# Scans and products over two states at a time in three groups of a state-space layer, beside indirect DMAs

## The chip, the cores and the metric

One core of one Trainium2 chip. The metric is the device time of one execution in microseconds; 494 us or so in what follows. Its engines are TensorE (PE), VectorE (DVE), ScalarE (ACT), GpSimd (POOL) and SyncE (SP, which here only issues DMAs); they run their own instruction streams and wait for each other by semaphores.

## The reference

The input x (2 x 512 tokens, 256 features) is normalised to xn, and the output is x + mamba(xn) + moe(xn), all in float32.

```
xz = xn @ in_proj.T ; x, z = split(xz)            # 512 channels each
x  = silu(conv4(x) + conv_b)
dt, Bm, Cm = split(x @ x_proj.T)                   # rank 128, 16 states, 16 states
dt = softplus(dt @ dt_proj.T + 2 * dt_proj_b)
h[l] = exp(dt[l] * A) * h[l-1] + dt[l] * Bm[l] * x[l]   # for each channel and state
y  = (sum over states of h * Cm + x * D) * z ; mamba = y @ out_proj.T
probs = softmax(xn @ gate.T) ; top 8 of 64 experts for each token
moe = sum over its 8 of prob * (silu(xn @ g_e.T) * (xn @ u_e.T)) @ w2_e.T
```

## The kernel before

**The state-space part.** Channels lie on partitions, time along the row. There are G = 8 groups (2 batches x 4 blocks of 128 channels), numbered 0 to 7, each with NS = 16 states of 512 columns. For each state `decay` (L764, ScalarE) writes dA = exp(dt * A), a "spread" writes dbu = dtu * B (`spread_u`, L573 on VectorE, L336 on GpSimd), `scan` (L579, VectorE) runs the recurrence from dA and dbu into the PSUM bank H, and `times_c` (L585, VectorE) multiplies H by C into a buffer of SBUF. TensorE adds these buffers into the bank Y_ACC with an identity matrix (`sum_states`, L981). `finish_group` (L592) adds x * D, multiplies by z. dA and dbu have two buffers of 512 columns each. C and B of all states lie as rows of bc, [128, 16, 2, 512].

**The experts.** 1024 x 8 rows of tokens are scattered to 128 tiles of 128 rows in HBM, an expert's rows together, by 64 indirect DMAs on GpSimd (L331), after the place is zeroed. Then the tiles go in pairs: TensorE transposes (`fetch`), multiplies (`gate_up`, `down`), ScalarE copies (`take_x`, `take_y`) and takes tanh, VectorE makes the gated product (`hidden`), SyncE loads weights and tokens and stores results (`load_w`, `load_x`, `store_y`). At the end 64 indirect DMAs on GpSimd (L379), eight for each output tile t of 128 tokens, gather each token's eight rows back into `rows[t % 4]`; `combine` (L1089) adds them on TensorE with diagonal matrices of the weights c8, which ScalarE makes in two sets of eight (L872), and `project_out` (L1098) adds the state-space part's output. ScalarE copies OUT[t] to SBUF (`output`), SyncE stores it. The last tile is added up on VectorE (L709).

**How the two are laid beside each other.** Group 0 runs on VectorE alone, spreads included (`pair0`, L610, called at L624 to L632), while GpSimd issues the scatters; `hc_first` gives 16 buffers for its products. Groups 1 to 5 run in the expert stage (`light`, `heavy`), spreads and pair sums then on GpSimd, and dA for most states in a PSUM bank. Groups 6 and 7 (G2, G3) again run on VectorE alone (L687 to L701), with a ring `hc_end` of eight buffers, while GpSimd issues the gathers. All orders are written by hand; each engine works through its own stream in order, so an instruction that waits holds back all behind it. GpSimd's first `spread_u` of group 1 is behind the last scatter; its first gather is behind the last pair sum and waits for the last stores (L369 to L371), and those stand behind TensorE's last `down` (L1085), ScalarE's `take_y` (L849) and SyncE's `store_y`. A gather for t >= 4 also waits for `combine` of tile t - 4 (L377). In groups 6 and 7 TensorE follows the states s = 0 to 31 (L1106 to L1125): sum of state s, then a quarter of `combine(s // 4 - 2)`, and by the table PROJ some projections.

**Semaphores that the steps use.** scan_ok, hc_ok, dA_ok, dbv_ok (VectorE's spreads) count states, acc_ok counts states summed, cb_ok combined rows, cb_out output tiles copied, g_ld a tile's gathers landed.

Of the kernel before, what the change touches and what calls it, by code (L numbers as in the profile page):

```python
# [53 lines left out]
def program(nc, x, w_in, par, w_x, w_dt, w_out, w_gate, w_moe, out, bc_dram, slot_x, slot_y):  # L54
    with ExitStack() as ctx:
# [85 lines left out]
        hc_first = whole + [wdt[:], xg[:, 0].rearrange("p j d -> p (j d)"), xg[:, 1].rearrange("p j d -> p (j d)"),  # L141
                            wx[:].rearrange("p t n -> p (t n)")[:, 0:L]] + [
            f[:].rearrange("p t e -> p (t e)") for f in (mask, prob, key)] + [hp[:], hc[:, 0], hc[:, 1]]
        hc_end = [hc[:, 0], hc[:, 1], xg[:, 0].rearrange("p j d -> p (j d)"), xg[:, 1].rearrange("p j d -> p (j d)")] + [
            f[:].rearrange("p t e -> p (t e)") for f in (prob, mask, key)] + [whole[4]]
# [166 lines left out]
        def _(pool):  # L312
# [71 lines left out]
        def _(dve):  # L384
# [188 lines left out]
            def spread_u(g, n, j):  # L573

                dve.wait_ge(scan_ok, g * NS + n + C - 1)
                nc.vector.tensor_tensor(dbu[:, j], at(dtu, g), bc[:, bass.ds(n, 1), 0].rearrange("p a l -> p (a l)"),  # L576
                                        ALU.mult).then_inc(dbv_ok, 1)

# [581 lines left out]
```

## Time and profile before

| | |
|---|---|
| runs of the kernel before | 493.36, 495.04, 497.84 us; median 495.04 |
| the profiled execution's own time | 494.29 us |
| its span in the profile | 492.5 us |
| mean granted TensorE clock in it | 0.914 of full speed |

The profile is one execution; its rows are times in microseconds from the start of the span. An engine's busy time is that of its instructions; waits and the issuing of plain DMAs don't count. An indirect DMA on GpSimd is an instruction that writes descriptors, so it counts, and its transfer goes on after it ends. "idle before <-X" names what released an instruction that waited. Consecutive VectorE instructions can overlap in the rows by up to 0.1 us, since one starts while the one before drains.

### The profile page before, as it was taken

How to read it: one execution, taken by the hardware profiler on the slowest of the kernel's cores; microseconds unless marked ns; L12 is line 12 of the kernel's file. 1: busy time of each engine (PE TensorE's matmuls, PEld its weight loads, DVE VectorE, ACT ScalarE, POOL GpSimd, SP SyncE). 2: the span in 40 equal slices, each digit the busy share in tenths (PEclk: the TensorE clock that was granted, in tenths of full speed). 3: DMA queues.
4: the chain of work that ended last, by engine and by line, in shares of the span. 5: the costliest groups of instructions: out<-in, count | busy, mean ns of one | idle time of the engine just before them, and what ended most of it. 6: DMA issues, size and time to landing. Idle time of an engine off the chain costs nothing.

```text
span 492.5 us, 8721 instructions
## 1 busy us (share of the span) xinstructions
PE 409.6 (83%) x2094; PEld 297.0 (60%) x2094; DVE 430.8 (87%) x647; ACT 248.6 (50%) x469; POOL 324.0 (66%) x281
## 2 busy tenths in 40 slices
PE   1986989018849999999999998899989949878996
PEld 1732434002228888888888886788969725546654
DVE  5297999989996998999899997999898889999994
ACT  1245179132335656566566665566647522455560
POOL 2000578777766788878866655788878647777772
PEclk9997899655568999999999999999989979998998
DMA  8999389922234999999999997989998743333432
GB/s 276 426 426 428 132 290 402 405 92 107 106 140 130 371 349 368 366 338 348 398 360 313 369 354 288 336 291 349 393 340 301 253 160 97 107 115 101 127 107 85
DMA packets 50809, 132.29 MB, mean 269 GB/s; under 512 B 7104, under 2 KB 11200, under 8 KB 48736
## 3 DMA queue, kind: packets, MB, share of 16 engines
q1 hardware_dynamic: 44640, 115.21, 64.0%
q0 software_dynamic: 6144, 16.79, 10.4%
q8 instruction: 11, 0.18, 0.1%
q14 instruction: 14, 0.11, 0.1%
HBM read 88.39 MB, written 43.58 MB: 268 GB/s over the span
## 4 chain that ended last, share of the span: by engine, by line
POOL 33%; issue 16%; DMA 15%; PE 14%; DVE 11%; SPq 7%; ACT 2%; POOLq 1%; DVEq 1%; ACTq 0%
POOL slot_x L331 14%; DMA slot_y<-x_sb 8%; POOL xw L379 7%; PE bank L1016 6%; DMA slot_x<-bc 6%; DVE bank L583 5%; PE bank L1027 4%; SPq L238 4%; POOL dt_sb L379 3%; POOL dtu L379 3%; POOL dbu L339 3%; DVE hc L589 3%; POOL hp L349 2%; PE bank L1003 2%; PE bank L1043 1%
## 5 line engine op out<-in xcount | busy, mean ns | idle before, releaser
L339 POOL TENSOR_TENSOR dbu<-dtu,bc 128x512 f32 x80 | 102.8, 1287 | 57.7 <-DVE bank L583 48.6
L331 POOL DMA_INDIRECT slot_x<-x_sb,slot x64 | 67.7, 1058 | 69.4 <-DMA slot_x<-bc 50.2
L583 DVE TENSOR_TENSOR_SCAN bank<-dA,dbu 128x512 f32<-128x512 f32 x68 | 91.9, 1352 | 10.7 <-PE bank L1027 1.7
L768 ACT ACTIVATE dA<-dt_sb,a_neg 128x512 f32<-128x512 f32 (+1 forms) x68 | 49.3, 726 | 67.9 <-DVE bank L583 67.8
L583 DVE TENSOR_TENSOR_SCAN bank<-bank,dbu 128x512 f32<-128x512 f32 x60 | 73.7, 1229 | 5.3
L1016 PE MATMUL bank<-x_sb,wring 128*128 128x128 f32 x528 | 66.5, 280 | 0.9 <-DMA wring<-w_moe 0.9
L589 DVE TENSOR_TENSOR hc<-bank,bc 128x512 f32<-128x512 f32 x90 | 61.7, 686 | 4.6 <-POOL hp L349 3.0
L1016 PEld LDWEIGHTS bank<-x_sb,wring 128*128 128x128 f32 x528 | 63.3, 196 | 1.8 <-issue 1.0
L1016 PE MATMUL bank<-x_sb,xw 128*128 128x128 f32 x512 | 63.0, 276 | 0.1
L1016 PEld LDWEIGHTS bank<-x_sb,xw 128*128 128x128 f32 x512 | 60.2, 193 | 0.3 <-DMA xw<-w_moe 0.3
L768 ACT ACTIVATE bank<-dt_sb,a_neg 128x512 f32 x60 | 41.6, 694 | 33.0 <-DVE bank L583 32.8
L794 ACT COPY x_sb<-bank 128x512 f32<-128x512 f32 x66 | 38.6, 585 | 34.7 <-DMA slot_y<-x_sb 26.5
L379 POOL DMA_INDIRECT xw<-slot_y,slot_r x32 | 33.5, 1046 | 15.0 <-issue 9.4
L1027 PE MATMUL bank<-wring,wdt 128*128 128x256 f32 x136 | 36.9, 394 | 7.5 <-ACT x_sb L794 7.0
L782 ACT COPY x_sb<-bank 128x512 f32<-128x512 f32 x64 | 37.8, 591 | 7.0 <-PE bank L1003 6.1
L986 PE MATMUL bank<-wring,ident 128*128 128x512 f32 x20 | 16.7, 927 | 25.6 <-DVE wring L589 25.6
L788 ACT ACTIVATE th<-bank 128x256 f32<-128x256 f32 x65 | 25.1, 387 | 24.9 <-PE bank L1016 24.8
L1027 PE MATMUL bank<-xw,wdt 128*128 128x256 f32 x128 | 33.9, 387 | 1.4 <-ACT x_sb L794 0.7
L349 POOL TENSOR_TENSOR mask<-hc 128x512 f32<-128x512 f32 x21 | 31.3, 1491 | 5.2 <-DVE hc L589 4.0
L606 DVE SCALAR_TENSOR_TENSOR wdt<-gt,bank 128x256 f32<-128x256 f32 x65 | 27.4, 421 | 6.8
L576 DVE TENSOR_TENSOR dbu<-dtu,bc 128x512 f32<-128x512 f32 x48 | 32.7, 682 | 0.5 <-DVEq L570 0.5
L603 DVE SCALAR_TENSOR_TENSOR gt<-th,bank 128x256 f32<-128x256 f32 x65 | 26.5, 407 | 5.7 <-ACT th L788 5.6
(169 smaller groups left out, 730.9 us busy)
## 6 DMA issues: line engine op xcount, KB each, us to landing
xw<-w_moe SPq DMA_DIRECT2D x64, 384.0 KB, 5.1
wring<-w_moe SPq DMA_DIRECT2D x64, 384.0 KB, 5.1
slot_y<-x_sb SPq DMA_DIRECT2D x66, 256.0 KB, 5.3
slot_x<-bc SPq DMA_DIRECT2D x16, 1024.0 KB, 21.9
bc<-bc_dram SPq DMA_DIRECT2D x8, 1024.0 KB, 15.9
xg<-slot_x SPq DMA_DIRECT2D x16, 512.0 KB, 5.8
xw<-slot_x SPq DMA_DIRECT2D x16, 512.0 KB, 5.8
x_sb<-x SPq DMA_DIRECT2D x2, 512.0 KB, 3.9
```

What stands on the lines that cost most here:

```text
L331: pool.indirect_dma_start(slot_x, bass.IndirectOffsetOnAxis(ap=slot[:, t * K + k:t * K + k + 1], axis=0), x_sb[:, t, :], None).then_inc(sc ...
L339: nc.gpsimd.tensor_tensor(dbu[:, j], at(dtu, g), bc[:, bass.ds(n, 1), 0].rearrange("p a l -> p (a l)"), ALU.mult).then_inc(dbu_ok, 1)
L349: nc.gpsimd.tensor_tensor(hps[j], hc[:, 0], hc[:, 1], ALU.add).then_inc(hp_ok, 1)
L379: pool.indirect_dma_start(rows[t % 4][:, k, :], None, slot_y, bass.IndirectOffsetOnAxis(ap=slot_r[:, t * K + k:t * K + k + 1], axis=0)).th ...
L576: nc.vector.tensor_tensor(dbu[:, j], at(dtu, g), bc[:, bass.ds(n, 1), 0].rearrange("p a l -> p (a l)"), ALU.mult).then_inc(dbv_ok, 1)
L583: nc.vector.tensor_tensor_scan(H[:], dA[:, j] if fall is None else fall, dbu[:, j], 0.0, ALU.mult, ALU.add).then_inc(scan_ok, 1)
L589: nc.vector.tensor_tensor(ring[n % len(ring)] if ring else hc[:, j], H[:], bc[:, bass.ds(n, 1), 1].rearrange("p a l -> p (a l)"), ALU.mult ...
L768: nc.scalar.activation(dA[:, j] if fall is None else fall, at(dt_sb, g), ACT.Exp, scale=a_neg[:, bass.ds(g, 1), bass.ds(n, 1)].rearrange(" ...
L782: nc.scalar.copy(xTs[:, i].rearrange("p b d -> p (b d)"), XT[:]).then_inc(xc_ok, 1)
L794: nc.scalar.copy(ysb[:, i].rearrange("p b d -> p (b d)"), YT[:]).then_inc(yc_ok, 1)
L1016: mm = nc.tensor.matmul(GU[1 - i % 2][:, (2 * half + j) * P:(2 * half + j + 1) * P], w_buf[w][:, k * 2 * P + half * P:k * 2 * P + (half + ...
L1027: mm = nc.tensor.matmul(YT[:, j * DM:(j + 1) * DM], hh[:, 2 * (i % 2) + j], w_buf[(2 * i + 4) % 8 + j][:, WGU:], start=True, stop=True)
```

## The change

In groups 0, 6 and 7 the states go in pairs. dA and dbu become two buffers of 2 x 512 columns (dA2, dbu2). `spread_two` multiplies dtu, repeated, by the B rows of two states in one instruction; `scan_two` runs one scan over 1024 columns into the banks 2 and 3, where the first dA column of the second state is 0 (set once), so that the second state starts afresh; `times_two` makes both products into one buffer of 1024 columns. `decay_two` is two instructions on ScalarE, the second one column shorter. Groups 1 to 5 keep their form.

The buffers for 1024-column products need neighbours in memory: prob, mask, key and hp become one tensor, wdt and wx another, and the banks one PSUM tensor. Output tiles t and t + 4 share a bank, half each; so more projections come ahead of the loop over states, and ScalarE's copy of tile t is two tiles later. There are three sets of weight matrices instead of two. TensorE's last `down` stands before the last sum of GpSimd's pairs. On ScalarE `decay_two(G2, 1)` comes before the last two `take_y`, and a wait for all products of group 0 before its expert stage. The z projection of group 5 goes last and to bank 7. The scratch for descriptors of software DMAs is set to 8192 bytes.

```diff
-        prob = sb("prob", [P, NT, E])
-        mask = sb("mask", [P, NT, E])
-        key = sb("key", [P, NT, E])
-        dA = sb("dA", [P, 2, L])
-        dbu = sb("dbu", [P, 2, L])
+        pmk = sb("pmk", [P, 4, L])
+        dA2 = sb("dA2", [P, 2, 2, L])
+        dbu2 = sb("dbu2", [P, 2, 2, L])
         hc = sb("hc", [P, 2, L])
-        wx = sb("wx", [P, DT, R + 3 * 2 * NS])
+        wdx = sb("wdx", [P, DI + DT * (R + 3 * 2 * NS)])
...
-        PS = [ctx.enter_context(nc.psum_tensor(f"bank{i}", [P, 512], F32)) for i in range(8)]
+        banks = ctx.enter_context(nc.psum_tensor("banks", [P, 8, 512], F32))
+        PS = [banks[:, i] for i in range(8)]
+        prob, mask, key = [pmk[:, i].rearrange("p (t e) -> p t e", t=NT) for i in range(3)]
+        hp = pmk[:, 3]
+        dA = dA2[:, :, 0]
+        dbu = dbu2[:, 0]
...
-        diag = w_all[:, 0:2 * K * P].rearrange("p (k q) -> p k q", k=2 * K)
+        diag = w_all.rearrange("p (k q) -> p k q", k=3 * K)
...
+        first_pairs = [w_all[:, 2 * i * L:2 * (i + 1) * L] for i in range(3)] + [
+            wdx[:, 0:2 * L], xg_f, pmk_f[:, 0:2 * L], pmk_f[:, 2 * L:4 * L], hc_f]
+        end_pairs = [hc_f, xg_f, pmk_f[:, 0:2 * L], pmk_f[:, 2 * L:4 * L]]
+        hc_first, hc_end = [[f[:, j * L:(j + 1) * L] for f in r for j in range(2)] for r in (first_pairs, end_pairs)]
...
-        OUT = [PS[i][:, 0:DM] for i in (4, 5, 6, 7, 1, 2, 4, 5)]
+        H2 = banks[:, 2:4]
+        OUT = [PS[4 + t % 4][:, t // 4 * DM:(t // 4 + 1) * DM] for t in range(NT)]
...
-        Z_BANK = [PS[i] for i in (0, 1, 2, 3, 1, 2, 4, 5)]
-        PROJ = {9: (4, 0), 11: (4, 1), 13: (5, 0), 15: (5, 1), 17: (6, 0), 19: (6, 1), 21: (7, 0), 23: (7, 1),
-                25: (6, 2), 27: (7, 2), 29: (4, 2), 30: (5, 2)}
+        Z_BANK = [PS[i] for i in (0, 1, 2, 3, 1, 7, 4, 5)]
+        PROJ = {25: (4, 2), 27: (5, 2), 29: (6, 2), 31: (7, 2)}
...
+            nc.gpsimd.memset(dA2[:, :, 1, 0:1], 0.0).then_inc(consts, 1)
...
-            def pair0(g, q, count, ring, after=None):
-
-                for j in range(2):
-                    n = 2 * q + j
-                    if n % PART == 0 and g and (n >= RING or g == G3):
-                        dve.wait_ge(acc_ok, g * NS + n - RING + PART + C)
-                    dve.wait_ge(dbv_ok, count + n + 1)
-                    scan(g, n, j)
-                    if j == 0 or after is None:
-                        spread_u(g, n + 1, 1 - j)
-                    elif len(after):
-                        spread_u(after[0], 0, 0)
-                    times_c(g, n, j, ring)
-
-            for q in range(NS // 4):
-                dve.wait_ge(bc_ld[q], 32)
-                if q == 0:
-                    spread_u(0, 0, 0)
-                    pair0(0, 0, 0, hc_first)
-                else:
-                    pair0(0, 2 * q - 1, 0, hc_first)
-                    pair0(0, 2 * q, 0, hc_first)
-            pair0(0, QG - 1, 0, hc_first, ())
+            def spread_two(g, p):
+
+                dve.wait_ge(scan_ok, g * NS + 2 * p - 2 + C)
+                nc.vector.tensor_tensor(dbu2[:, p % 2], dtu[:, g:g + 1].broadcast_to([P, 2, L]), bc[:, 2 * p:2 * p + 2, 0],
+                                        ALU.mult).then_inc(dbv_ok, 2)
+
+            def scan_two(g, p, count):
+
+                dve.wait_ge(dA_ok, g * NS + 2 * p + 2)
+                dve.wait_ge(dbv_ok, count + 2 * p + 2)
+                dve.wait_ge(hc_ok, g * NS + 2 * p + C)
+                nc.vector.tensor_tensor_scan(H2.rearrange("p a l -> p (a l)"), dA2[:, p % 2].rearrange("p a l -> p (a l)"),
+                                             dbu2[:, p % 2].rearrange("p a l -> p (a l)"), 0.0, ALU.mult, ALU.add).then_inc(scan_ok, 2)
+
+            def times_two(g, p, ring):
+
+                dve.wait_ge(scan_ok, g * NS + 2 * p + 2 + C)
+                if p % 2 == 0 and g and (2 * p >= RING or g == G3):
+                    dve.wait_ge(acc_ok, g * NS + 2 * p - RING + PART + C)
+                nc.vector.tensor_tensor(ring[p % len(ring)].rearrange("p (a l) -> p a l", a=2), H2, bc[:, 2 * p:2 * p + 2, 1],
+                                        ALU.mult).then_inc(hc_ok, 2)
+
+            dve.wait_ge(bc_ld[0], 32)
+            spread_two(0, 0)
+            for p in range(QG):
+                scan_two(0, p, 0)
+                if p < QG - 1:
+                    if p % 2:
+                        dve.wait_ge(bc_ld[(p + 1) // 2], 32)
+                    spread_two(0, p + 1)
+                times_two(0, p, first_pairs)
...
-            spread_u(G2, 0, 0)
-            dve.wait_ge(hp_ok, (G2 - G1) * QG + 1)
-            dve.wait_ge(t_ok, PAIRS)
-            dve.wait_ge(ye_ok, PAIRS + 2 + C)
-            pair0(G2, 0, NS, hc_end)
-            finish_group(G2 - 1)
-            for q in range(1, QG - 1):
-                pair0(G2, q, NS, hc_end)
-            pair0(G2, QG - 1, NS, hc_end, (G3,))
-            pair0(G3, 0, 2 * NS, hc_end)
-            finish_group(G2)
-            for q in range(1, QG - 1):
-                pair0(G3, q, 2 * NS, hc_end)
-            pair0(G3, QG - 1, 2 * NS, hc_end, ())
+            spread_two(G2, 0)
+            for g in (G2, G3):
+                for p in range(QG):
+                    scan_two(g, p, (1 + g - G2) * NS)
+                    if p < QG - 1:
+                        spread_two(g, p + 1)
+                    elif g == G2:
+                        spread_two(G3, 0)
+                    if g == G2 and p == 0:
+                        dve.wait_ge(hp_ok, (G2 - G1) * QG + 1)
+                    if g == G2 and p == 1:
+                        dve.wait_ge(t_ok, PAIRS)
+                    times_two(g, p, end_pairs)
+                    if p == 1:
+                        finish_group(g - 1)
             finish_group(G3)
...
-            for n in range(NS):
-                decay(0, n, n % 2)
-                if 11 <= n < 15:
-                    keep_z(n - 7)
+            def decay_two(g, p):
+
+                for j in range(2):
+                    nc.scalar.activation(dA2[:, p % 2, j, j:], dt_sb[:, g, j:], ACT.Exp,
+                                         scale=a_neg[:, g, 2 * p + j:2 * p + j + 1]).then_inc(dA_ok, 1)
+
+            for p in range(QG):
+                act.wait_ge(scan_ok, max(2 * p - 2, 0) + C)
+                decay_two(0, p)
+                if p == 5:
+                    keep_z(4)
+                    keep_z(5)
+                if p == 6:
+                    keep_z(6)
+                    keep_z(7)
...
+            act.wait_ge(hc_ok, NS + C)
...
-            decay(G2, 1, 1)
+            nc.scalar.activation(dA2[:, 0, 1, 1:], dt_sb[:, G2, 1:], ACT.Exp, scale=a_neg[:, G2, 1:2]).then_inc(dA_ok, 1)
             tanh(PAIRS, 0)
...
+            decay_two(G2, 1)
...
-            with act.Fori(1, NS // 4 + 1) as q:
-                for j in range(2):
-                    decay(G2, 2 * q + j, j)
+
+            def weights(t, ks):
+                for k in ks:
+                    if t >= 3:
+                        act.wait_ge(cb_ok, (t - 2) * K + k + 1)
+                    nc.scalar.activation(diag[:, t % 3 * K + k], ident[:], ACT.Copy, scale=c8[:, t, k:k + 1]).then_inc(dg_ok, 1)
 
             def output(t):
                 nc.scalar.copy(x_sb[:, t], OUT[t]).then_inc(cb_out, 1)
 
-            for t in range(NT - 1):
-                for i in range(4):
-                    s = 4 * (t + 2) + i + 2
-                    if s < 2 * NS:
-                        decay(G2 + s // NS, s % NS, s % 2)
-                    if i == 1 and 1 <= t <= 4:
-                        act.wait_ge(cb_ok, t * K + K)
-                        output(t - 1)
-                    for k in (2 * i, 2 * i + 1):
-                        if t:
-                            act.wait_ge(cb_ok, (t - 1) * K + k + 1)
-                        nc.scalar.activation(diag[:, t % 2 * K + k], ident[:], ACT.Copy, scale=c8[:, t, k:k + 1]).then_inc(dg_ok, 1)
+            for j in range(2 * QG + 1):
+                if j < 2 * QG - 2:
+                    act.wait_ge(scan_ok, G2 * NS + 2 * j + 2 + C)
+                    decay_two(G2 + (j + 2) // QG, (j + 2) % QG)
+                if j >= 3:
+                    weights((j - 3) // 2, range((j - 3) % 2 * 4, (j - 3) % 2 * 4 + 4))
+                if j >= 8 and j % 2 == 0:
+                    t = (j - 8) // 2
+                    if t < 4:
+                        act.wait_ge(cb_ok, (t + 1) * K + K)
+                        output(t)
...
+            down(PAIRS // 4, 1)
             sum_quad((G2 - G1) * (NS // 4) - 1)
-            down(PAIRS // 4, 1)
...
-                    nc.tensor.matmul(OUT[t], ident[:], x_sb[:, t], start=False, stop=False)
+                    if t >= 4:
+                        pe.wait_ge(cb_out, t - 3)
+                    nc.tensor.matmul(OUT[t], ident[:], x_sb[:, t], start=False, stop=False, skip_group_check=True)
...
-                    nc.tensor.matmul(OUT[t], diag[:, t % 2 * K + k], rows[t % 4][:, k], start=False,
-                                     stop=(k == K - 1 and t < 4)).then_inc(cb_ok, 1)
+                    nc.tensor.matmul(OUT[t], diag[:, t % 3 * K + k], rows[t % 4][:, k], start=False,
+                                     stop=(k == K - 1 and t < 4), skip_group_check=True).then_inc(cb_ok, 1)
...
+            for t in range(2):
+                for k in range(DT):
+                    project_out(t, k)
             for n in range(NS // 2):
                 sum_states(G2, n, hc_end, PART if n % PART == PART - 1 else 0)
-                if n == 6:
+                if n == 2:
                     pe.wait_ge(yc_ok, PAIRS + 2 + C)
+                if n == 4:
+                    pe.wait_ge(yz_ok, DT + 2)
                 for k in (n % 2 * 2, n % 2 * 2 + 1):
-                    project_out(n // 2, k)
+                    if n < 4:
+                        project_out(2 + n // 2, k)
+                    else:
+                        project_out(n, k % 2)
...
-                    if k == 0:
-                        if t >= 6:
-                            pe.wait_ge(cb_out, t - 5)
-                        else:
-                            pe.wait_ge(row_ok[t - 4], NS + 1)
+                    pe.wait_ge(cb_out, t - 3)
...
-    nc = bacc.Bacc("TRN2", target_bir_lowering=False, num_devices=1)
+    nc = bacc.Bacc("TRN2", target_bir_lowering=False, num_devices=1, dynamic_dma_scratch_size=8192)
```

## Rows read from the trace of the kernel before

**Rows 1.** The page, part 1: busy time, share of the span and instructions of each engine.
```profile
PE 409.6 (83%) x2094; PEld 297.0 (60%) x2094; DVE 430.8 (87%) x647; ACT 248.6 (50%) x469; POOL 324.0 (66%) x281
```
**Rows 2.** The page, part 4: the chain that ended last, its shares by line.
```profile
POOL slot_x L331 14%; DMA slot_y<-x_sb 8%; POOL xw L379 7%; PE bank L1016 6%; DMA slot_x<-bc 6%; DVE bank L583 5%; PE bank L1027 4%; SPq L238 4%; POOL dt_sb L379 3%; POOL dtu L379 3%; POOL dbu L339 3%; DVE hc L589 3%; POOL hp L349 2%; PE bank L1003 2%; PE bank L1043 1%
```
**Rows 3.** The same chain in order of time: start, us, what.
```profile
53.95 1.40 POOL slot_x L331
...
139.92 2.44 DMA slot_x<-x_sb,slot
142.38 3.48 DMA xg<-slot_x
145.99 1.11 PE bank L1003 x4
...
400.33 1.29 POOL xw L379
...
482.92 2.78 DMA dtu<-slot_y,slot_r
```
**Rows 4.** Timeline, group 0: start, us, engine, line, operation, count [idle before <-releaser].
```profile
105.05 1.33 ACT L768 ACTIVATE dA<-dt_sb,a_neg 128x512 f32<-128x512 f32 x2
105.86 1.23 DVE L583 TENSOR_TENSOR_SCAN bank<-dA,dbu 128x512 f32<-128x512 f32 x1 [1.06 <-ACT dA L768]
106.00 1.86 POOL L331 DMA_INDIRECT slot_x<-x_sb,slot  x1 [0.31 <-issue]
107.00 0.68 DVE L576 TENSOR_TENSOR dbu<-dtu,bc 128x512 f32<-128x512 f32 x1
...
108.16 0.96 POOL L331 DMA_INDIRECT slot_x<-x_sb,slot  x1 [0.30 <-issue]
...
109.43 0.96 POOL L331 DMA_INDIRECT slot_x<-x_sb,slot  x1 [0.30 <-issue]
109.54 0.67 DVE L576 TENSOR_TENSOR dbu<-dtu,bc 128x512 f32<-128x512 f32 x1
...
110.94 1.23 DVE L583 TENSOR_TENSOR_SCAN bank<-dA,dbu 128x512 f32<-128x512 f32 x1
```
**Rows 5.** Timeline, scatters beside products of 1024 columns, 55 to 74 us.
```profile
55.63 1.21 DVE L489 TENSOR_TENSOR xg<-key,k 128x1024 f32<-128x1024 f32 x1
...
55.65 2.04 POOL L331 DMA_INDIRECT slot_x<-x_sb,slot  x1 [0.30 <-issue]
58.00 0.96 POOL L331 DMA_INDIRECT slot_x<-x_sb,slot  x1 [0.30 <-issue]
...
73.43 1.26 DVE L489 TENSOR_TENSOR xg<-key,k 128x1024 f32<-128x1024 f32 x1
73.44 0.96 POOL L331 DMA_INDIRECT slot_x<-x_sb,slot  x1 [0.31 <-issue]
```
**Rows 6.** Timeline, the last copies of the experts' results and the first gathers.
```profile
393.67 0.59 ACT L794 COPY x_sb<-bank 128x512 f32<-128x512 f32 x1 [0.39 <-PE bank L1027]
...
396.88 0.59 ACT L794 COPY x_sb<-bank 128x512 f32<-128x512 f32 x1 [2.62 <-PE bank L1027]
...
404.41 0.67 DVE L576 TENSOR_TENSOR dbu<-dtu,bc 128x512 f32<-128x512 f32 x1
404.49 1.42 POOL L379 DMA_INDIRECT xw<-slot_y,slot_r  x1 [0.30 <-issue]
...
406.21 1.58 POOL L379 DMA_INDIRECT xw<-slot_y,slot_r  x1 [0.30 <-issue]
406.95 0.68 DVE L576 TENSOR_TENSOR dbu<-dtu,bc 128x512 f32<-128x512 f32 x1
```
**Rows 7.** Timeline, the end: last product, last gathers, last tile.
```profile
479.40 0.69 DVE L589 TENSOR_TENSOR wring<-bank,bc 128x512 f32<-128x512 f32 x1
...
481.67 0.95 POOL L379 DMA_INDIRECT dtu<-slot_y,slot_r  x1 [0.30 <-issue]
...
485.80 4.13 DVE L709 SCALAR_TENSOR_TENSOR x_sb<-dtu,c,x_sb 128x256 f32<-128x256 f32 x8 [2.95 <-DMA dtu<-slot_y,slot_r]
```

More of the change, by code:

```diff
@@ L116, in program @@
         gt = sb("gt", [P, 2 * INTER])
-        hp = sb("hp", [P, L])
-        PS = [ctx.enter_context(nc.psum_tensor(f"bank{i}", [P, 512], F32)) for i in range(8)]
+        banks = ctx.enter_context(nc.psum_tensor("banks", [P, 8, 512], F32))
[4 more added lines that the diff above has]
+        dbu = dbu2[:, 0]
+        wdt = wdx[:, 0:DI]
+        wx = wdx[:, DI:].rearrange("p (t n) -> p t n", t=DT)
         xT = xw[:, 0].rearrange("p (k t) -> p k t", k=KD)
@@ L137, in program @@
         w_all = wring[:].rearrange("p a b -> p (a b)")
-        diag = w_all[:, 0:2 * K * P].rearrange("p (k q) -> p k q", k=2 * K)
+        diag = w_all.rearrange("p (k q) -> p k q", k=3 * K)
         whole = [w_all[:, i * L:(i + 1) * L] for i in range(6)]
         sp_e = [dA[:, 0], dA[:, 1]] + whole
[L141 to L145, printed above, removed]
+        xg_f = xg[:].rearrange("p a j d -> p (a j d)")
+        hc_f = hc[:].rearrange("p a l -> p (a l)")
+        pmk_f = pmk[:].rearrange("p a l -> p (a l)")
+        first_pairs = [w_all[:, 2 * i * L:2 * (i + 1) * L] for i in range(3)] + [
+            wdx[:, 0:2 * L], xg_f, pmk_f[:, 0:2 * L], pmk_f[:, 2 * L:4 * L], hc_f]
+        end_pairs = [hc_f, xg_f, pmk_f[:, 0:2 * L], pmk_f[:, 2 * L:4 * L]]
+        hc_first, hc_end = [[f[:, j * L:(j + 1) * L] for f in r for j in range(2)] for r in (first_pairs, end_pairs)]
         u_g = u[:].rearrange("p b d l -> p (b d) l")
@@ L203, in program @@
         bc_v = bc_dram.rearrange("(c n) l -> c n l", c=2)
-        CONSTS = 6
+        CONSTS = 7
         RT_SUB, RT_PROB, RT_MAX, RT_REP, RT_MASK = 2, 5, 5 + NT, 5 + 2 * NT, 6 + 2 * NT
@@ L319, in _ @@
                            allow_small_or_imprecise_dtypes=True).then_inc(consts, 1)
-            pool.wait_ge(consts, 4)
+            nc.gpsimd.memset(dA2[:, :, 1, 0:1], 0.0).then_inc(consts, 1)
+            pool.wait_ge(consts, 5)
             nc.gpsimd.affine_select(out=ident[:], in_=ones[:], compare_op=ALU.is_equal, fill=0.0, base=0,
@@ L571, in _ @@
             dve.sem_inc(y_out, 1)
[L573 to L577, printed above, removed]
             def scan(g, n, j, fall=None):
@@ L583, in scan, with times_c @@
                 nc.vector.tensor_tensor_scan(H[:], dA[:, j] if fall is None else fall, dbu[:, j], 0.0, ALU.mult, ALU.add).then_inc(scan_ok, 1)
-            def times_c(g, n, j, ring=None):
+            def times_c(g, n, j):
                 s = g * NS + n
                 dve.wait_ge(scan_ok, s + C + 1)
-                nc.vector.tensor_tensor(ring[n % len(ring)] if ring else hc[:, j], H[:], bc[:, bass.ds(n, 1), 1].rearrange("p a l -> p (a l)"),
+                nc.vector.tensor_tensor(hc[:, j], H[:], bc[:, bass.ds(n, 1), 1].rearrange("p a l -> p (a l)"),
                                         ALU.mult).then_inc(hc_ok, 1)
@@ L954, in project_z @@
                     pe.wait_ge(split, 2)
-                if 4 <= g < 6:
-                    pe.wait_ge(z_ok, g - 2)
+                if g == 4:
+                    pe.wait_ge(z_ok, 2)
+                if g == 5:
+                    pe.wait_ge(dt_max, G)
                 if g >= 6:
@@ L963, in project_z @@
                     mm.then_inc(z_ps, 1)
-                if g == G - 1:
+                if g == 5:
                     mm.then_inc(z_ps, 4)
@@ L971, in _ @@
                 project_dt(4 + g)
-            for g in range(4, G):
+            for g in (4, 6, 7, 5):
                 project_z(g)
@@ L1094, in combine @@
                     pe.wait_ge(dg_ok, t * K + k + 1)
-                    nc.tensor.matmul(OUT[t], diag[:, t % 2 * K + k], rows[t % 4][:, k], start=False,
-                                     stop=(k == K - 1 and t < 4)).then_inc(cb_ok, 1)
+                    nc.tensor.matmul(OUT[t], diag[:, t % 3 * K + k], rows[t % 4][:, k], start=False,
+                                     stop=(k == K - 1 and t < 4), skip_group_check=True).then_inc(cb_ok, 1)
             def project_out(t, k):
                 b, c = t // (L // P), t % (L // P)
-                return nc.tensor.matmul(OUT[t], u[:, b, k, c * P:(c + 1) * P], wout[:, k], start=(k == 0),
-                                        stop=(k == DT - 1 and t >= 4))
+                return nc.tensor.matmul(OUT[t], u[:, b, k, c * P:(c + 1) * P], wout[:, k], start=(k == 0 and t < 4),
+                                        stop=(k == DT - 1 and t >= 4), skip_group_check=True)
             pe.wait_ge(ld_wout, 16)
```

1 line of the change is left out of this document (removed).

## Prediction, made before the changed kernel was run

> **What bounds the kernel now.** I read four views, from coarse to fine. First the page's busy shares [rows 1]: VectorE is the busiest engine (87%), TensorE 83%, GpSimd only 66%, so shares alone point at VectorE and at this change, which shortens VectorE's work. Then the chain that ended last [rows 2]: its largest piece is GpSimd's 64 scatters (L331, 14% of the span), and the 64 gathers (L379, 7 + 3 + 3%) come with them. The chain in order of time [rows 3] shows where: the scatters run from 53.95 to 139.92 without a break, the last lands 2.44 us later and releases the first load of gathered tokens (142.38, 3.48 us), and that releases TensorE's first transpose of the expert stage at 145.99. The gathers start at 400.33, the last is issued at 482.92, lands 2.78 us later, and the span ends at 492.5. So exactly in group 0 (104 to 144) and in groups 6 and 7 (397 to 480), where the change works, GpSimd's queue of indirect DMAs sets the end and VectorE runs beside it: VectorE's last product ends at 480.1, and then it waits for the gathers until 485.80 [rows 7]. The question is not what VectorE saves, but what its new instructions do to GpSimd.
>
> **How the two engines stand to each other.** The fine timeline answers that. An undisturbed indirect DMA takes 0.95 us and 0.30 us to the next, 1.25 us in all (481.67 to 482.92 in rows 7 and 3, no holding instruction beside them); a scatter needs about 1.27 (108.16 to 109.43 in rows 4). Others take longer, and always the same way: the one at 106.00 took 1.86 us, with a scan running from 105.86 and the next VectorE instruction starting at 107.00 [rows 4]; the one at 55.65 took 2.04 us, beside a 1024-column product of two SBUF tensors started at 55.63 and 1.21 us long [rows 5]; those at 404.49 and 406.21 took 1.42 and 1.58 us, until a spread ended (404.41 + 0.67) and until a scan gave way to a spread (406.95) [rows 6]. All fit one reading: some 0.11 us after its start an indirect DMA asks for something that a VectorE instruction with two SBUF inputs holds to its end (106.00 + 0.11 + the 0.90 lost = 107.01; 406.21 + 0.11 + 0.63 = 406.95). Scans (dA, dbu) and spreads (dtu, bc) are such instructions; the product with C reads a bank and bc and is not. Between two holding instructions one request gets through: that is the one at 109.43, granted at the scan-to-spread seam at 109.54 [rows 4]. The next request, 1.25 to 1.27 later, falls into the free product (open until the next scan, 1.40 after the seam, 110.94), and the one after that would come at 2.50 to 2.53 and finds the next seam at 2.54. Two requests per state of 2.54 us: today's scans fit GpSimd almost without loss.
>
> The Trainium skill states this as a rule ("SBUF — State Buffer", section "Who interferes with whom"): a VectorE instruction with two SBUF inputs contends with a GpSimd instruction that reads SBUF, and the later one waits for the whole instruction. The rows above agree. The same section infers that building descriptors needs only the write side and so is not touched by such products; by that alone nothing would be lost and the first rival below would hold. The 2.04 and 1.86 us speak against it.
>
> **The change part by part.**
>
> *VectorE, two states at a time.* Per pair of states one instruction goes for each of scan, spread and product. 512 more columns cost a two-SBUF product 1.21 - 0.67 = 0.54 us [rows 5, 6]. A 1024-column scan is not shown: it lies between 1.23 + 0.54 = 1.77 and 2 x 1.23 = 2.46 [rows 4]. Taking the same fixed part as the products have (0.67 - 0.54, some 0.14 us), it is 1.23 + 1.09 = 2.32, which I take. A pair now is 2 x 2.54 = 5.08; it becomes 2.54 + 1.09 + 0.54 + 0.54 = 4.71, 0.37 less. Over 8 pairs of group 0 that is 3 us, of which about 0.6 goes back because the first scan waits for two decays (ScalarE's pair of them ends at 106.4, rows 4); over the 16 pairs at the end 6 us. Neither lies on the path: at the end it only lengthens the wait for the gathers.
>
> *GpSimd in group 0.* New rhythm: scan holds 2.2 us, seam, spread holds 1.1, product is free; from the seam to the next scan 1.40 + 2 x 0.54 = 2.48 us, and seam to seam 4.71. Requests come at 0 (seam), 1.27 (free), 2.53, and then the scan holds everything until 4.71. Is the third let in? It comes 0.05 us after the scan's recorded start (0.02 for a gather). At 73.44 an indirect DMA asked at 73.55, 0.12 after the recorded start of a product of two SBUF tensors (73.43), and was let in without loss while that product took 1.26 instead of 1.21 us [rows 5]. So an instruction takes hold some 0.12 us after its recorded start, and the third request passes: I take three per pair, with two as the other bound. Today it is four per 5.08 us. Counting: 27 of the 64 scatters start from 106.00 on (26 of them 1.27 apart, 108.16 to 139.92), so that one is the 38th; the first seam is at 106.45 + 2.23 = 108.7 and takes the 38th, each seam takes three more, and the eighth at 141.7 takes the 59th; five more at 1.266 put the last request at 148.0, where it was at 140.0. That is +8.0 us. Everything behind it (landing, load, first transpose) follows; spreads of group 1 queue behind the scatters on GpSimd and wait as long, VectorE waits for them, and half a microsecond may come back because scans of group 1 no longer wait for group 0. So +7.5.
>
> *The hand-over to the gathers.* The last down projection no longer stands behind the sum of GpSimd's pair, but ScalarE now makes two decays (1.44 us) before the copy that this projection waits for; that copy moves from 393.67 to 394.7, and the last copy from 396.88 to about 396.5 [rows 6]. The gathers begin 0.4 us earlier, at 399.95.
>
> *GpSimd in groups 6 and 7.* VectorE's second pair starts at about 400.5. One request precedes it, then three per pair, one more perhaps at each of the two places where a group is finished. Fourteen seams (pairs 1 to 14) give 42, so the seam of the last pair, at 400.5 + 14 x 4.71 + 2 x 1.17 + 2.23 = 471.0, takes the 44th to 46th request. From there VectorE holds nothing, and 18 to 20 more at 1.25 end at 493.5 to 496. The last request was at 483.0. That is +10.5 to +13, I take +12. After it nothing changes: landing, eight accumulations (4.13 us), store [rows 7].
>
> *Costed at nothing.* Three weight sets, shared output banks, output copies two tiles later, other order of projections and of the z projections: ScalarE is busy half the time [rows 1], TensorE's work here is the same in sum and gets more time if the gathers come slower, and the copies need combines of tiles long landed. If gathers come late, TensorE's combine of a tile holds back sums, but the ring of four pairs asks for 8 tiles' rows only at pair 8, 16 at pair 10, 32 at pair 14, less than three per pair gives. The memset of the first dA column is at the start beside DMAs. The smaller scratch of the software DMA costs 0 if descriptors of a few DMAs fit (a gather lands within 2.8 us, so two or three are open), at most 1.5 us a gather if each waited for the one before.
>
> **Sum.** 494.29 (profiled execution; median of the runs 495.04, 0.15% above) + 7.5 + 12 = 513.8, say 514 us, 3.9% slower.
>
> **Rivals.**
> 1. *Only a short part of a long instruction holds GpSimd back.* Then scatters keep 1.27 and gathers run at 1.25: 399.95 + 63 x 1.25 + 0.3 = 479.0 for the last start instead of 482.92, and 490.4 us. For it: from 58 us on scatters ran undisturbed beside 1024-column products (0.96 us each, the first at 58.00, rows 5). Against it: their rhythms agree by chance there, and 55.65 lost 1.08 us. It decides as long as gathers follow each other within 1.31 us on the mean, today's value (82.6 / 63). Chance 0.16; it is the no-change case, shared between within 1% and just over it.
> 2. *The third request comes too late* (the scan takes hold at once). Two per pair in both places: the last scatter asks at 141.7 + 12 x 1.266 = 156.9 (+16.9), the gathers have 32 done at 471.0 and end at 511 (+28): 539 us. If this holds for the scatters alone (their spacing is the longer one), 523; for the gathers alone, 530. For it: the margin is under 0.1 us. Chance 0.24 in all.
> 3. *The delay is milder*: VectorE drifts, or GpSimd wins extra slots where VectorE waits, 500 to 507 us. Chance 0.12.
>
> The forecast (506 to 518) has 0.48. Range 499 to 532: it leaves out rival 1 and the worst form of rival 2. A measurement of this kernel tells about 1% from no change. Faster by over 1%: 0.07; within 1%: 0.10; slower: 0.83.
>
> **What the new profile would show.** Scans of 1024 columns near 2.3 us, pairs 4.7 apart; scatters in group 0 in a pattern of two undisturbed and one of 1.9 us or so (three per pair), TensorE's first transpose of the expert stage at about 153.5; gathers with the same pattern until VectorE's last product at about 479 of the new time, then some 18 at 1.25. I am wrong if indirect DMAs beside 1024-column scans take 0.96 us throughout, or if the expert stage itself changes its length, which nothing in the diff explains.

## The result, and the profile after

The changed kernel takes 513.73 us (median of 10 runs, 511.32 to 516.07) beside 496.71 us for the kernel before (10 runs): ratio 1.0345, 95% interval 1.0313 to 1.0377. The profiled execution took 512.82 us, its span is 510.9 us, 18.4 more than before.

The page's busy shares and, below them, its chain by line answer to [rows 1] and [rows 2]:

```profile
PE 404.3 (79%) x2094; PEld 299.9 (59%) x2094; DVE 425.0 (83%) x575; ACT 245.2 (48%) x469; POOL 342.9 (67%) x282
...
POOL slot_x L337 14%; DMA slot_y<-x_sb 6%; PE banks L1042 6%; DMA slot_x<-bc 5%; DVE banks L583 4%; SPq L243 4%; POOL pmk L355 4%; POOL xw L385 4%; PE banks L1053 4%; POOL dbu L345 3%; DVE hc L589 3%; DVE banks L621 2%; PE banks L1029 2%; SPq L266 1%; POOL dtu L385 1%
```

The gathers' share of the chain fell (L385), although they take longer. A chain takes one releaser at each step; at the gathers that also wait for a combine it turns off to TensorE and VectorE, while GpSimd's idle time there is the usual 0.30 us. The durations settle it, not the shares.

VectorE has 72 instructions and 5.8 us less; GpSimd has 18.9 us more, although its only new instruction is a small memset. The groups say where they are; first the two kinds of indirect DMA before, then the changed kernel (busy us, mean ns of one, idle before):

```profile
L331 POOL DMA_INDIRECT slot_x<-x_sb,slot x64 | 67.7, 1058 | 69.4 <-DMA slot_x<-bc 50.2
L379 POOL DMA_INDIRECT xw<-slot_y,slot_r x32 | 33.5, 1046 | 15.0 <-issue 9.4
```

```profile
L621 DVE TENSOR_TENSOR_SCAN banks<-dA,dbu 128x1024 f32<-128x1024 f32 x24 | 56.1, 2336 | 3.1 <-DVE dbu L613 0.4
L337 POOL DMA_INDIRECT slot_x<-x_sb,slot x64 | 75.4, 1178 | 71.3 <-DMA slot_x<-bc 49.8 <-issue 21.5
L385 POOL DMA_INDIRECT xw<-slot_y,slot_r x32 | 39.5, 1235 | 12.6 <-issue 9.1 <-DMA slot_y<-x_sb 3.1 <-PE banks L1121 0.3
```

The scatters are L337 now, the gathers L385 (half of them in the group shown). The timeline of group 0 shows one pair and the next:

```profile
109.18 0.96 POOL L337 DMA_INDIRECT slot_x<-x_sb,slot  x1 [0.30 <-issue]
...
110.45 0.96 POOL L337 DMA_INDIRECT slot_x<-x_sb,slot  x1 [0.30 <-issue]
110.49 2.30 DVE L621 TENSOR_TENSOR_SCAN banks<-dA,dbu 128x1024 f32<-128x1024 f32 x1
...
111.71 1.84 POOL L337 DMA_INDIRECT slot_x<-x_sb,slot  x1 [0.30 <-issue]
112.70 1.21 DVE L613 TENSOR_TENSOR dbu<-dtu,bc 128x1024 f32<-128x1024 f32 x1
113.83 1.21 DVE L629 TENSOR_TENSOR wring<-banks,bc 128x1024 f32<-128x1024 f32 x1
113.86 0.96 POOL L337 DMA_INDIRECT slot_x<-x_sb,slot  x1 [0.31 <-issue]
...
115.17 2.30 DVE L621 TENSOR_TENSOR_SCAN banks<-dA,dbu 128x1024 f32<-128x1024 f32 x1
```

By the prediction's reading a DMA asks 0.11 us after its start. The DMAs of 109.18 and 110.45 lose nothing; the one of 111.71 asks while the scan of 110.49 runs and gets in when the spread starts at 112.70: 111.71 + 0.11 + the 0.88 lost = 112.70. The DMA of 110.45 asks 0.07 us after the next scan's recorded start and still passes. That makes three DMAs per 4.68 us. Further on in the same stretch something new stands:

```profile
135.09 1.84 POOL L337 DMA_INDIRECT slot_x<-x_sb,slot  x1 [0.30 <-issue]
...
139.56 2.06 POOL L337 DMA_INDIRECT slot_x<-x_sb,slot  x1 [2.63 <-issue]
```

The 57th scatter starts 2.63 us after the 56th ended instead of 0.30, and nothing in the profile releases it. The chain in order of time then reads (answering to [rows 3]; start, us, what):

```profile
149.51 2.42 DMA slot_x<-x_sb,slot
151.95 3.56 DMA xg<-slot_x
155.63 1.11 PE banks L1029 x4
```

The first transpose of the expert stage is 9.64 us later than before. At the end, GpSimd's timeline (answering to [rows 6] and [rows 7]):

```profile
408.16 1.01 POOL L385 DMA_INDIRECT xw<-slot_y,slot_r  x1 [3.14 <-DMA slot_y<-x_sb]
...
424.72 0.94 POOL L385 DMA_INDIRECT xw<-slot_y,slot_r  x1 [0.30 <-issue]
425.97 1.87 POOL L385 DMA_INDIRECT xw<-slot_y,slot_r  x1 [0.30 <-issue]
428.14 0.95 POOL L385 DMA_INDIRECT xw<-slot_y,slot_r  x1 [0.30 <-issue]
429.39 0.95 POOL L385 DMA_INDIRECT xw<-slot_y,slot_r  x1 [0.30 <-issue]
430.65 1.86 POOL L385 DMA_INDIRECT xw<-slot_y,slot_r  x1 [0.30 <-issue]
...
478.60 1.87 POOL L385 DMA_INDIRECT xw<-slot_y,slot_r  x1 [0.30 <-issue]
480.77 0.95 POOL L385 DMA_INDIRECT xw<-slot_y,slot_r  x1 [0.30 <-issue]
...
501.21 0.95 POOL L385 DMA_INDIRECT dtu<-slot_y,slot_r  x1 [0.30 <-issue]
```

One long gather in three (one in four at the two places where a group is closed) until VectorE's last scan, then none but one: it takes 1.35 us (492.05), beside a product of two SBUF tensors (L597, 491.88 to 492.57). From the first to the last gather it is 93.05 us (408.16 to 501.21) instead of 82.59. VectorE is done with its products at 481.05 and, apart from closing group 7, waits for the last landing:

```profile
479.82 1.23 DVE L629 TENSOR_TENSOR pmk<-banks,bc 128x1024 f32<-128x1024 f32 x1
...
504.15 4.13 DVE L718 SCALAR_TENSOR_TENSOR x_sb<-dtu,c,x_sb 128x256 f32<-128x256 f32 x8 [11.58 <-DMA dtu<-slot_y,slot_r]
```

In sum, the 18.4 us are: +9.64 to the first transpose, -1.81 from there to the first gather (252.53 instead of 254.34), +10.46 over the gathers, +0.11 behind them.

### The profile page after: what moved, and what is told of

It is laid out like the page before. It is cut to its first block, busy times and chain, and to the rows that moved or that the text cites. A ratio compares the mean times of both kernels' runs of the same rounds, so it can differ in the third digit from the quotient of the medians.

```text
span 510.9 us, 8614 instructions
## 1 busy us (share of the span) xinstructions
PE 404.3 (79%) x2094; PEld 299.9 (59%) x2094; DVE 425.0 (83%) x575; ACT 245.2 (48%) x469; POOL 342.9 (67%) x282
## 4 chain that ended last, share of the span: by engine, by line
POOL 27%; issue 18%; PE 15%; DVE 15%; DMA 14%; SPq 8%; POOLq 1%; ACT 1%; DVEq 1%; ACTq 0%
POOL slot_x L337 14%; DMA slot_y<-x_sb 6%; PE banks L1042 6%; DMA slot_x<-bc 5%; DVE banks L583 4%; SPq L243 4%; POOL pmk L355 4%; POOL xw L385 4%; PE banks L1053 4%; POOL dbu L345 3%; DVE hc L589 3%; DVE banks L621 2%; PE banks L1029 2%; SPq L266 1%; POOL dtu L385 1%
## 5 line engine op out<-in xcount | busy, mean ns | idle before, releaser
L337 POOL DMA_INDIRECT slot_x<-x_sb,slot x64 | 75.4, 1178 | 71.3 <-DMA slot_x<-bc 49.8
L583 DVE TENSOR_TENSOR_SCAN banks<-banks,dbu 128x512 f32<-128x512 f32 x60 | 73.7, 1229 | 5.3
L1042 PE MATMUL banks<-x_sb,wring 128*128 128x128 f32 x528 | 67.6, 283 | 0.2 <-DMA wring<-w_moe 0.2
L1042 PEld LDWEIGHTS banks<-x_sb,wring 128*128 128x128 f32 x528 | 64.6, 199 | 0.8 <-issue 0.6
L1042 PE MATMUL banks<-x_sb,xw 128*128 128x128 f32 x512 | 62.5, 275 | 0.1
L777 ACT ACTIVATE banks<-dt_sb,a_neg 128x512 f32 x60 | 41.6, 693 | 41.2 <-DVE banks L583 40.8
L355 POOL TENSOR_TENSOR pmk<-hc 128x512 f32<-128x512 f32 x41 | 56.8, 1385 | 5.8 <-DVE hc L589 4.3
L1042 PEld LDWEIGHTS banks<-x_sb,xw 128*128 128x128 f32 x512 | 59.7, 192 | 0.3 <-issue 0.3
L589 DVE TENSOR_TENSOR hc<-banks,bc 128x512 f32<-128x512 f32 x80 | 55.0, 688 | 5.5 <-POOL pmk L355 4.6
L621 DVE TENSOR_TENSOR_SCAN banks<-dA,dbu 128x1024 f32<-128x1024 f32 x24 | 56.1, 2336 | 3.1 <-DVE dbu L613 0.4
L814 ACT COPY x_sb<-banks 128x512 f32<-128x512 f32 x66 | 38.5, 583 | 28.0 <-DMA slot_y<-x_sb 25.6
L385 POOL DMA_INDIRECT xw<-slot_y,slot_r x32 | 39.5, 1235 | 12.6 <-issue 9.1
L802 ACT COPY x_sb<-banks 128x512 f32<-128x512 f32 x64 | 37.8, 590 | 5.4 <-PE banks L1029 4.6
L606 DVE SCALAR_TENSOR_TENSOR wdx<-gt,banks 128x256 f32<-128x256 f32 x65 | 27.4, 421 | 6.8
```

The costliest lines, as they stand in the source:

```text
L337: pool.indirect_dma_start(slot_x, bass.IndirectOffsetOnAxis(ap=slot[:, t * K + k:t * K + k + 1], axis=0), x_sb[:, t, :], None).then_inc(sc ...
L355: nc.gpsimd.tensor_tensor(hps[j], hc[:, 0], hc[:, 1], ALU.add).then_inc(hp_ok, 1)
L385: pool.indirect_dma_start(rows[t % 4][:, k, :], None, slot_y, bass.IndirectOffsetOnAxis(ap=slot_r[:, t * K + k:t * K + k + 1], axis=0)).th ...
L583: nc.vector.tensor_tensor_scan(H[:], dA[:, j] if fall is None else fall, dbu[:, j], 0.0, ALU.mult, ALU.add).then_inc(scan_ok, 1)
L589: nc.vector.tensor_tensor(hc[:, j], H[:], bc[:, bass.ds(n, 1), 1].rearrange("p a l -> p (a l)"), ALU.mult).then_inc(hc_ok, 1)
L621: nc.vector.tensor_tensor_scan(H2.rearrange("p a l -> p (a l)"), dA2[:, p % 2].rearrange("p a l -> p (a l)"), dbu2[:, p % 2].rearrange("p ...
```

## The experiments

The theory: a VectorE instruction with both inputs in SBUF holds back an indirect DMA's request to its end, and a 1024-column scan holds too long for the requests' rhythm. Rivals: the price is in the other edits (shared banks, later copies, weight sets, scratch), or in the width as such. Ratios are to runs of the kernel before made beside each version.

**One part undone at a time.** `g0_single` takes group 0 back:

```diff
-            for p in range(QG):
-                scan_two(0, p, 0)
...
+            for q in range(NS // 4):
+                dve.wait_ge(bc_ld[q], 32)
...
+                    pair0(0, 2 * q - 1, 0, hc_first)
+                    pair0(0, 2 * q, 0, hc_first)
...
-                decay_two(0, p)
+                decay(0, n, n % 2)
```

> The changed kernel with group 0 back to one state at a time, groups 6 and 7 still in pairs. Holding theory: the last scatter starts near 140.3 instead of 149.5, everything behind shifts, 504 to 506 us. Rival (the 2.6 us stop of GpSimd's queue ahead of the 57th scatter comes from the smaller descriptor scratch): the stop stays here too, and the last scatter starts near 142.5, 506 to 508 us.

Measured: 505.32 us, ratio 1.0214 (1.0174 to 1.0253). The stop ahead of the 57th scatter stays, and the first transpose is at 149.59 instead of 155.63, 6.0 us earlier: so group 0's pairs cost some 6 us (7.1 if counted from the 34th scatter, which starts at 101.90 here and at 100.88 in the changed kernel). The rest of the 9.64, 3.6 us, has another source: 2.33 are the stop, 1.0 is there already at the 56th scatter (130.73, before 129.76), and the 57th takes 0.24 longer.

`end_single` takes groups 6 and 7 back, everything else stays:

```diff
-            for g in (G2, G3):
-                for p in range(QG):
-                    scan_two(g, p, (1 + g - G2) * NS)
...
+            for q in range(2, QG - 1):
+                pair0(G2, q, NS, hc_end)
...
-                    decay_two(G2 + (j + 2) // QG, (j + 2) % QG)
+                one(2 * j + 4)
...
+                one(2 * j + 5)
```

Here `one(s)` is a single `decay`.

> The changed kernel with groups 6 and 7 back to one state at a time (bank sharing, three weight sets and later copies kept), group 0 still in pairs. Holding theory: gathers follow at 1.27 instead of 1.48 us on the mean, the stretch from the first gather to the end is 92 us as in the kernel before instead of 102.7: 502 to 505 us. Rival (bank sharing, later copies or weight sets cost part of it): 507 us or more.

Measured: 501.55 us, ratio 1.0161 (1.0101 to 1.0220). The profiled execution goes from the first gather (405.34) to the last (488.17) in 82.83 us, as before (82.59); at most 0.2 us is left there for the rival of the other edits. The time is 0.45 us under the expected 502 to 505, with four runs from 499.51 to 506.71.

`both_single` is both edits together:

> The changed kernel with groups 0, 6 and 7 all back to one state at a time; bank sharing, three weight sets, later copies, the order at the hand-over and the scratch of 8192 bytes stay. If these other edits cost nothing but the stop at the 57th scatter: that of the kernel before with the small scratch, less up to a microsecond for the earlier hand-over, 494 to 498 us. Rival (the other edits have a price of their own): above 499 us.

Measured: 497.63 us, ratio 1.0025 (0.9989 to 1.0062). The two parts add up: 1.0345 - 1.0214 = 0.0131 for group 0 and 1.0345 - 1.0161 = 0.0184 for the end give 1.0030 for both undone, well within the intervals. The other edits together are not told from nothing. From the 17th to the 56th its scatters follow those of the kernel before within 0.03 us (the 56th: 129.78, before 129.76), and then:

```profile
129.78 0.97 POOL L337 DMA_INDIRECT slot_x<-x_sb,slot  x1 [0.30 <-issue]
133.38 0.98 POOL L337 DMA_INDIRECT slot_x<-x_sb,slot  x1 [2.63 <-issue]
```

The kernel before, with the scratch at its default size, has its 57th at once:

```profile
131.03 0.96 POOL L331 DMA_INDIRECT slot_x<-x_sb,slot  x1 [0.30 <-issue]
```

**The scratch alone**, `before_8k`:

```diff
-    nc = bacc.Bacc("TRN2", target_bir_lowering=False, num_devices=1)
+    nc = bacc.Bacc("TRN2", target_bir_lowering=False, num_devices=1, dynamic_dma_scratch_size=8192)
```

> The kernel before with only the descriptor scratch at 8192 bytes. If the scratch is free: 495 to 498 us, no stop in the scatters. If it causes the stop of 2.3 us ahead of the 57th scatter: the stop appears at the same place, the last scatter starts near 142.2, and the time is some 2.3 us (0.5%) longer.

Measured: 498.01 us, ratio 1.0052 (1.0024 to 1.0080), and the stop at the same place in the kernel before's timeline:

```profile
131.18 0.96 POOL L331 DMA_INDIRECT slot_x<-x_sb,slot  x1 [0.30 <-issue]
...
134.77 1.20 POOL L331 DMA_INDIRECT slot_x<-x_sb,slot  x1 [2.63 <-issue]
```

The scratch is the only edit, so the smaller scratch causes the stop. It is 2.33 us longer than the usual 0.30, and with the waits that follow the last eight scatters take 2.55 us longer (12.71 instead of 10.16 from the 56th to the last); the runs give 0.5% (0.24% to 0.80%).

**The hold taken away.** `in_place` keeps the pairs, but the spread writes into the two banks that the scan overwrites, so that the scan reads only dA from SBUF. The spread of a pair then has to stand behind the product of the pair before it, so VectorE's order is spread, scan, product:

```diff
-                nc.vector.tensor_tensor(dbu2[:, p % 2], dtu[:, g:g + 1].broadcast_to([P, 2, L]), bc[:, 2 * p:2 * p + 2, 0],
+                nc.vector.tensor_tensor(H2, dtu[:, g:g + 1].broadcast_to([P, 2, L]), bc[:, 2 * p:2 * p + 2, 0],
...
-                                             dbu2[:, p % 2].rearrange("p a l -> p (a l)"), 0.0, ALU.mult, ALU.add).then_inc(scan_ok, 2)
+                                             H2.rearrange("p a l -> p (a l)"), 0.0, ALU.mult, ALU.add).then_inc(scan_ok, 2)
```

> The changed kernel, but in groups 0, 6 and 7 the spread writes into the two banks that the scan then overwrites in place, so the scan has only one input in SBUF (dA); order spread, scan, product. If the 1024-column scan holds GpSimd back because both its inputs are in SBUF: no indirect DMA is held by a scan any more, at most one per pair by the 1.1 us spread; pairs take some 4.9 us on VectorE instead of 4.67, scatters and gathers follow each other at 1.25 to 1.30 us on the mean instead of 1.56, the last gather starts near 480 and the time is 490 to 496 us. Rival (the width of the instructions or the new order on TensorE and ScalarE costs the time, whatever the inputs): 511 to 515 us, indirect DMAs of 1.8 us remain.

Measured: 494.43 us, ratio 0.9983 (0.9962 to 1.0004): the width of the instructions as such costs nothing that the runs can tell. Its timeline, with scans as long as ever:

```profile
109.16 2.30 DVE L621 TENSOR_TENSOR_SCAN banks<-dA,banks 128x1024 f32<-128x1024 f32 x1
110.16 0.96 POOL L337 DMA_INDIRECT slot_x<-x_sb,slot  x1 [0.30 <-issue]
111.42 0.96 POOL L337 DMA_INDIRECT slot_x<-x_sb,slot  x1 [0.30 <-issue]
```

The DMA of 110.16 asks in the middle of the scan and loses nothing; that row, and not only the time, sets aside the order as the cause. A pair takes 5.13 us (112.91 to 118.04 between spreads; 4.9 were expected), 0.45 more than in the changed kernel: VectorE's round is slower and the kernel faster by 3.6% of the kernel before (1.0345 and 0.9983), some 18 us.

**The long scan cut in two**, `split_scan`:

```diff
-                nc.vector.tensor_tensor_scan(H2.rearrange("p a l -> p (a l)"), dA2[:, p % 2].rearrange("p a l -> p (a l)"),
-                                             dbu2[:, p % 2].rearrange("p a l -> p (a l)"), 0.0, ALU.mult, ALU.add).then_inc(scan_ok, 2)
+                for j in range(2):
+                    nc.vector.tensor_tensor_scan(H2[:, j], dA2[:, p % 2, j], dbu2[:, p % 2, j], 0.0, ALU.mult, ALU.add).then_inc(scan_ok, 1)
```

> The changed kernel with each scan over 1024 columns cut into two of 512 (spreads and products stay in pairs). Holding theory with its seams, from the offsets measured: a pair takes 4.74 us, and requests are let in at the seam of the two scans, not before the end of the spread, and once in the free product: still three per pair, 1.58 us apart on the mean, 511 to 516 us. Rival (it is the single long scan that costs the time): scatters and gathers go back to 1.27 to 1.35 us, 494 to 502 us.

Measured: 513.99 us (two runs), ratio 1.0372 (1.0315 to 1.0429), not told from the changed kernel.

```profile
117.36 0.96 POOL L337 DMA_INDIRECT slot_x<-x_sb,slot  x1 [0.30 <-issue]
...
117.49 2.40 DVE L622 TENSOR_TENSOR_SCAN banks<-dA,dbu 128x512 f32<-128x512 f32 x2
118.62 0.96 POOL L337 DMA_INDIRECT slot_x<-x_sb,slot  x1 [0.30 <-issue]
119.80 1.20 DVE L613 TENSOR_TENSOR dbu<-dtu,bc 128x1024 f32<-128x1024 f32 x1
119.89 1.94 POOL L337 DMA_INDIRECT slot_x<-x_sb,slot  x1 [0.30 <-issue]
...
122.14 0.96 POOL L337 DMA_INDIRECT slot_x<-x_sb,slot  x1 [0.30 <-issue]
```

One DMA asks at the seam of the two scans (118.62), one is held by the spread (119.89) until the product starts, and one asks when the product has ended, just ahead of the next scan, and passes (122.14, as 117.36 in the round before): still three in 4.77 us. What counts is not the longest instruction, but how many requests, 1.25 to 1.27 apart, find an opening in each round. One state at a time gives two per 2.54 us; shorter scans under paired spreads do not.

**A version to keep.** `in_place_12k` is `in_place` with half the dbu buffer, now unused, given to the scratch:

```diff
-        dbu2 = sb("dbu2", [P, 2, 2, L])
+        dbu2 = sb("dbu2", [P, 1, 2, L])
...
-    nc = bacc.Bacc("TRN2", target_bir_lowering=False, num_devices=1, dynamic_dma_scratch_size=8192)
+    nc = bacc.Bacc("TRN2", target_bir_lowering=False, num_devices=1, dynamic_dma_scratch_size=12288)
```

> in_place with the descriptor scratch at 12288 bytes. If the stop comes when the scratch is used up (8192 bytes: ahead of the 57th indirect DMA), it now comes ahead of the 85th or 86th, among the gathers, still on the path: the last scatter starts near 138.5, a gather waits 2.3 us more near 425, and the time stays at 493 to 495 us. If only a small scratch stops at all: no stop, 491 to 493 us.

Measured: 491.80 us, ratio 0.9922 (0.9893 to 0.9951); no stop anywhere in its 128 indirect DMAs. By its profile, from the first to the last gather it is 81.09 us instead of 82.59, and from the first transpose to the first gather 251.81 instead of 254.34. Run once more as `in_place_12k_again`:

> The same kernel as in_place_12k, beside end_banks on the same chip: 0.990 to 0.995 of the kernel before.

Measured: 492.32 us, ratio 0.9934 (0.9908 to 0.9960). `best` changes ScalarE's order:

```diff
-            decay_two(G2, 1)
             for j in range(2):
                 take_y(PAIRS + j, j, PAIRS // 2)
+            decay_two(G2, 1)
```

> in_place_12k with ScalarE's last two copies of expert results ahead of its two decays for the second pair of group 6. If GpSimd's chain sets the end: the first gather starts about 1.1 us earlier against the last pair sum, 1 us less than in_place_12k, 490 to 493 us. Rival (VectorE's second scan then waits for its decays and the gathers are held again): the same time as in_place_12k.

Measured: 492.77 us, ratio 0.9945 (0.9912 to 0.9978), not told from `in_place_12k`. Its last copy comes 1.07 us after the start of GpSimd's last sum (395.21 and 394.14) instead of 1.53 (394.94 and 393.41), so the edit brings half a microsecond at that place; the first gather stands 4.51 us behind the start of that sum instead of 5.19, 0.7 us nearer and not the 1.1 expected.

The second question of the change is whether pairs are worth anything once nothing is held. `end_banks` has groups 6 and 7 unpaired, each spread written to one of two free banks:

```diff
+                nc.vector.tensor_tensor(ROW[n % 2][:], dtu[:, g], bc[:, n, 0], ALU.mult).then_inc(dbv_ok, 1)
...
+                    nc.vector.tensor_tensor_scan(H[:], dA[:, j], ROW[j][:], 0.0, ALU.mult, ALU.add).then_inc(scan_ok, 1)
```

> in_place_12k with groups 6 and 7 one state at a time: each spread writes to one of two free banks, the scan reads dA from SBUF and that bank, so no scan holds GpSimd, as in in_place_12k, but nothing is paired. A state takes 2.54 us, two 5.08 against 5.12 of the pair in place. If the pairing is worth nothing once GpSimd sets the end: gathers at 1.25 to 1.27 us and within 1.5 us of in_place_12k beside it, 490.5 to 493.5 us. Rival (fewer VectorE instructions do help the end): 2 us or more slower than in_place_12k.

Measured: 490.41 us, ratio 0.9887 (0.9857 to 0.9918), beside 0.9934 (0.9908 to 0.9960) for `in_place_12k_again`: not slower without the pairs at the end (group 0 keeps them). It is 1.9 us under that version, more than the 1.5 expected. Its gathers run at 1.24 to 1.30 us, but for the 5th and 6th, and again pass within a scan (432.78 to 434.01):

```profile
432.78 1.23 DVE L623 TENSOR_TENSOR_SCAN banks<-dA,banks 128x512 f32<-128x512 f32 x1
433.17 0.94 POOL L385 DMA_INDIRECT dtu<-slot_y,slot_r  x1 [0.30 <-issue]
```

It has the lowest time of those tried, though its interval overlaps that of the pairs in place.

## Why the prediction was right, point by point

- **What bounds the kernel** (GpSimd's indirect DMAs in both stretches, VectorE beside them): shown. `in_place` makes VectorE's round slower and the kernel faster; `end_banks` without pairs at the end loses nothing.
- **What a two-SBUF-input instruction holds**: shown by `in_place`, where the scan is as long as in the changed kernel and one of its inputs has moved to PSUM. VectorE's order differs too, but a DMA that asks in the middle of that scan takes 0.96 us. The 0.11 us from a DMA's start to its request was inferred and fits every row above. Rival 1 (only a short part holds) is out. The row given for it was weak: the scatter of 58.00 asks at the seam before an instruction with one tensor as input (L499, a reduction, 58.14), and that of 75.97, later in the same timeline, took 1.35 us beside a product of two SBUF tensors.
- **A pair of 4.71 us**: 4.68 measured; the scan took 2.30 instead of 2.32.
- **Three requests per pair, not two**: right in both places, but it rested on one row and a margin under 0.1 us, so part of it is luck. Rival 2 had named the danger correctly: the request of the DMA of 110.45 passed 0.07 us after the scan's start.
- **Group 0, +8.0 us to the last scatter**: 9.59 measured (139.92 to 149.51), made of two errors of opposite sign. The stop, with the waits behind it 2.55 us, was costed at nothing, since I asked only whether a few open DMAs' descriptors fit; `before_8k` shows that as the missing term. Without it 7.0 us are left, 1.0 less than forecast. Most of that is the first scan, which did not wait 0.6 us for a second decay: it started at 105.82, 0.20 us after the spread's end, so the first seam came at 108.03 and not at 108.7. Seven rounds of 4.68 instead of 4.71 are another 0.2.
- **The expert stage follows and gives half a microsecond back**: it gave 1.19. The last product of the experts' stage (L606) started 8.45 us later than before (402.29, 393.84) where the first transpose was 9.64 later. A change of the stage's length was named as a sign of being wrong, and this one is not explained. From the first transpose to the first gather it is 254.32 us in `before_8k`, as in the kernel before, and 251.2 to 253.9 in every version with the other edits, paired or not; so it comes with one of them, and which one was not tried.
- **Hand-over 0.4 us earlier**: 0.6, from that product to the first gather (5.87 instead of 6.49).
- **Gathers, +12 us with the earlier start**: 10.46 - 0.62 = 9.84, below even the forecast's own 10.5 to 13. The last pair's seam took the 47th gather, not the 44th to 46th, since both group ends let one more through and two passed ahead of the second pair's scan where I had counted one.
- **The sum**, 494.29 + 7.5 + 12: the profile gave 8.45 + 9.84 and 0.11 behind the last gather, 18.4 in all, and the profiled execution's own time rose by 18.5. The runs' median of 513.73 stands nearer to 514 than the terms deserve, and that is luck: the stop was missed, the first decay and the gathers were overcharged, and the runs of the kernel before gave 496.71 and not the 494.29 that the sum starts from. The rise is 3.45%, 17 us, where 3.9% and 19.5 us were forecast.
- **Costed at nothing**: the edits other than the scratch, right within what `both_single` tells (-0.1% to +0.6%, the stop included).

## What to carry to other kernels

Before a busy engine is made faster, ask whose rhythm its instructions set: here VectorE gave up 5.8 us of work it was not awaited for, and the path through GpSimd's queue, which set the end, grew by 18 us (2.6 of them from the smaller scratch). Where GpSimd issues indirect DMAs on the path, try to keep one input of each long VectorE instruction beside it in PSUM, and count the openings per round against GpSimd's 1.25 us. And treat a scratch cut down to make room for buffers as an edit with a price of its own, to be measured alone.

## What the hardware showed that I had not expected

With 8192 bytes of descriptor scratch GpSimd's queue stops once, idle for 2.63 us instead of 0.30, always between the 56th and the 57th indirect DMA of 128 rows (the profiles of the changed kernel, `both_single`, `before_8k`, `in_place`, `g0_single`, `end_single` and `split_scan` all show it there); with 12288 bytes and with the default size of the kernel before none of the 128 shows it, and with 8192 it does not come again among the gathers. What happens in it, and why only once, stays open.
